# Cross-attention of a two-layer decoder: the context's norm moved into the key and value weights

**Profile.** The page is one execution under the profiler, slowest core; times in us unless marked ns, Lnnn a source line. Parts: engine busy times, 40 slices in busy tenths (PEclk is TensorE's granted clock), DMA queues, the critical chain, the costliest instruction groups (busy, mean ns, idle before and its releaser), DMA issues. The chain is left out here.

```text
span 2136.3 us, 61112 instructions
## 1 busy us (share of the span) xinstructions
PE 1843.8 (86%) x21586; PEld 1357.6 (64%) x21586; DVE 1382.6 (65%) x3373; ACT 1012.0 (47%) x2025; POOL 1010.8 (47%) x1077
## 2 busy tenths in 40 slices
PE   7999979997999499948887599999999999984664
PEld 4677758886888377736565367676676767652332
DVE  3777765775877544425555367777777767655998
ACT  2555543442111034425555245555555555534997
POOL 1333331221777624368662245656565655642433
PEclk8999997998999699969999599999999999986766
DMA  6311117993211299643430101010101010001111
GB/s 189 107 35 36 35 33 259 330 330 131 67 51 51 74 311 283 196 131 109 122 101 17 51 25 36 27 36 27 36 27 36 26 38 25 21 9 31 59 59 43
DMA packets 157246, 192.98 MB, mean 90 GB/s; under 512 B 27987, under 2 KB 140758, under 8 KB 157157
## 3 DMA queue, kind: packets, MB, share of 16 engines
q1 hardware_dynamic: 146885, 189.20, 28.2%
q0 software_dynamic: 10272, 2.62, 0.6%
HBM read 140.91 MB, written 77.51 MB: 102 GB/s over the span
## 5 line engine op out<-in xcount | busy, mean ns | idle before, releaser
L3020 DVE TENSOR_REDUCE xa_kq<-xa_A 100x4 f32<-100x1444 f32 x128 | 212.6, 1661 | 156.7 <-PE xa_A L2688 156.7
L2847 ACT ACTIVATE xa_prob<-xa_A 121x1600 f32<-121x1600 f32 x96 | 144.5, 1505 | 232.7 <-PE xa_A L2715 232.7
L2923 POOL TENSOR_TENSOR xa_prob<-xa_prob,xa_exp_bias 121x1600 f32<-121x1600 f32 x64 | 228.9, 3576 | 40.7 <-ACT xa_prob L2847 40.7
L1438 POOL DMA_INDIRECT slot_rows<-rt_x_again,rt_slot_u x150 | 155.3, 1035 | 67.6 <-issue 62.4
L2948 POOL TENSOR_TENSOR xa_o_rstd<-xa_o_var,xa_power 100x1 f32<-100x1 f32 x32 | 17.8, 557 | 237.9 <-DVE xa_o_var L3060 237.9
L2715 PEld LDWEIGHTS xa_A<-xa_q2T,xa_kqT 17*121 17x121 f32 x3072 | 92.3, 184 | 45.9 <-issue 28.9
L2688 PE MATMUL xa_A<-xa_kqT 16*100 16x361 f32 x1024 | 112.3, 508 | 6.8 <-ACT xa_prob L2847 6.8
L1685 POOL DMA_INDIRECT contrib<-ex_y,ex_place_u x64 | 62.4, 975 | 115.3 <-ACT ex_y L1737 102.5
L2715 PE MATMUL xa_A<-xa_q2T,xa_kqT 17*121 17x100 f32 x3072 | 108.5, 278 | 4.8 <-DVE xa_kq L3020 4.2
L2632 PE MATMUL xa_C<-xa_wk,xa_rows_T 128*121 128x256 f32 x384 | 103.8, 409 | 1.7 <-ACT xa_rows_T L2827 1.7
L2632 PE MATMUL xa_C<-xa_wv,xa_rows_T 128*121 128x256 f32 x384 | 100.7, 399 | 0.0
(11 more groups left out here) (355 smaller groups left out, 4967.2 us busy)
## 6 DMA issues: line engine op xcount, KB each, us to landing
ex_w<-in_w13T SPq DMA_DIRECT2D x64, 352.0 KB
contrib<-xs_zero SPq DMA_DIRECT2D x30, 640.0 KB
la_rows<-contrib SPq DMA_DIRECT2D x16, 1200.0 KB
xs_ctxT<-in_ctxT SPq DMA_DIRECT2D x32, 512.0 KB
xa_rows_t<-in_ctx SPq DMA_DIRECT2D x96, 121.0 KB
ex_w<-in_w2T SPq DMA_DIRECT2D x64, 176.0 KB
slot_rows<-xs_zero SPq DMA_DIRECT2D x32, 272.0 KB
ex_x_t<-slot_rows SPq DMA_DIRECT2D x64, 136.0 KB, 4.4
```

Of the source, the lines that this page charges most:

```text
L1438: nc.gpsimd.indirect_dma_start(slot_rows, bass.IndirectOffsetOnAxis(slot_u[:, k, n:n + 1], 0), x_again[:, k, :], None, bounds_check=SLOTS ...
L2847: nc.scalar.activation(prob[:, n, :].rearrange("p (h a) -> p h a", h=HPG), A[:ROWS, :, 0:G * T], ACT.Exp, scale=EXP_SCALE).then_inc(exp_re ...
L2923: nc.gpsimd.tensor_tensor(chunk, chunk, exp_bias[:, n, :].unsqueeze(1).to_broadcast([ROWS, HEADS, T]), ALU.mult).then_inc(biased, 1)
L3020: nc.vector.tensor_reduce(kq[:T, k, NCH, 4 * j:4 * j + 4, DH:DH + 1].rearrange("p h o -> p (h o)"), A[:T, :, 0:src_len], axis=AXIS_X, op=A ...
```

**Old kernel.**

| | before |
|---|---|
| median of 3 runs | 2140.83 us (2139.06 to 2141.72) |
| the profiled execution's own time | 2138.05 us |
| its span in the trace | 2136.3 us |
| busy over the whole span | PE 1843.8, DVE 1382.6, ACT 1012.0, POOL 1010.8 us |
| busy from 1387 to 1473 us, inside the stage's loop | PE 85.39, DVE 62.33, ACT 48.28, POOL 50.92 us; granted TensorE clock 1.00 |
| busy from 1190 to 1220 us, the stage's start | PE 13.80, DVE 12.77, ACT 5.76, POOL 6.74 us; granted TensorE clock 0.60 |
| one turn of the loop (start of one `score` 0 to the next, 1502.23 to 1523.80 us) | 21.57 us |

**Task.**

```python
def _L1_xattn_ref(decoder_hidden, encoder_output, Wqkv, Wout, b_out, Wgate, b_gate, gamma, beta):
    ...
    residual = decoder_hidden
    q_in = _layernorm(decoder_hidden, gamma, beta)
    kv_in = _layernorm(encoder_output, gamma, beta)
    q = q_in @ Wqkv[:D_MODEL].T
    k = kv_in @ Wqkv[D_MODEL:2 * D_MODEL].T
    v = kv_in @ Wqkv[2 * D_MODEL:].T
    ...
    q = _rope(q, cos[:L_q], sin[:L_q])
    k = _rope(k, cos[:L_kv], sin[:L_kv])
    scores = jnp.einsum('bhqd,bhkd->bhqk', q, k) * SCALE
    scores = scores + _temporal_bias(L_q, L_kv)[None, None, :, :]
    attn = jax.nn.softmax(scores, axis=-1)
    attended = jnp.einsum('bhqk,bhkd->bhqd', attn, v)
    ...
    attended = attended @ Wout.T + b_out
    gate = jax.nn.sigmoid(attended @ Wgate.T + b_gate)
    return gate * attended + (1.0 - gate) * residual

x = _layernorm(x + _L0_attn_ref(...))
x = _layernorm(x + _L0_xattn_ref(...))
x = _layernorm(x + _L0_ffn_ref(...))
x = _layernorm(x + _L1_attn_ref(...))
x = _layernorm(x + _L1_xattn_ref(x, ctx_1024, ...))
x = _layernorm(x + _L1_ffn_ref(...))
```

**Patch.** Writing the context's norm as (row - mean) * rstd * gamma + beta, the change puts each factor elsewhere. Before the loop gamma is multiplied into the key and value weights (`wkv`), and the mean over the rows of each column is taken off them (a matmul with a constant matrix, then a subtraction), so that the product with raw context rows has the mean removed. rstd goes per batch into the rotation tables (`cos_r`, `sin_r`, on GpSimd) and into the scale of the values' copy out of PSUM on ScalarE. beta times the key weights becomes a rotated table `k_bias`, which GpSimd adds to the keys of every batch (`add_key_bias`, 3 x 16 x 16 elements a row); beta times the value weights goes through the output weights into the two output biases, before the loop. The transposed context comes straight from DRAM in a second layout, `ctx_cols`, by one more DMA per batch; the row-wise load stays, for mean and variance. Only the queries' lot is still normalised, transposed and copied. In the orders, ScalarE's `normalise` and GpSimd's `raise_power` go to the end of the turn, `finish_rope` goes ahead of `raise_power`, and `turn_kq` 2 goes ahead of `attend` 1, so that one `turn_kq` instead of two is behind it. The filling of `kq` goes from VectorE to GpSimd.

```diff
...
         bo_wide = s.sb("bo_wide", [P, KC, T])
+        beta_wide = s.sb("beta_wide", [P, KC, ROWS])
+        bvT = s.sb("bvT", [P, KC, T])
+        part = s.sb("part", [P, P])
+        wkv = s.sb("wkv", [P, KC, 2 * D])
+        k_bias = s.sb("k_bias", [ROWS, NCH, HEADS, DH])
+        cos_r = s.sb("cos_r", [ROWS, 2, LOTS, H2])
+        sin_r = s.sb("sin_r", [ROWS, 2, LOTS, H2])
...
+        x_n = s.sb("x_n", [ROWS, 2, D])
...
+        rstd = s.sb("rstd", [ROWS, 2, LOTS])
+        nmean = s.sb("nmean", [ROWS, 1])
...
+                def columns(b):
+                    k = b[1] % 2
+                    sp.wait_ge(v_done, at(b, 2, -2))
+                    sp.dma_start(rows_T[:, k, :, 0:src_len], w["ctx_cols"][b[0] * 2 + b[1]]).then_inc(cols_loaded[k], 16)
+
...
                 rows((0, 0))
+                columns((0, 0))
...
+                    if has(3):
+                        columns(later(b, 3))
...
-                pe.wait_ge(wide_ready, 1)
+                pe.wait_ge(gained, 2 * KC)
+                pe.wait_ge(part_set, 1)
+                for c in range(KC):
+                    last = nc.tensor.matmul(A[:, 0, :], part[:], wkv[:, c, :], start=(c == 0), stop=(c == KC - 1))
+                last.then_inc(meaned, 1)
+                pe.wait_ge(wide_ready, 2)
+                for i in range(KC):
+                    for c in range(KC):
+                        last = nc.tensor.matmul(A[:, 2, i * T:(i + 1) * T], wv[:, c, i * P:(i + 1) * P], beta_wide[:, c, 0:T],
+                                                start=(c == 0), stop=(c == KC - 1))
+                for c in range(KC):
+                    last = nc.tensor.matmul(A[:ROWS, 1, 0:D], beta_wide[:, c, :], wk[:, c, :], start=(c == 0), stop=(c == KC - 1))
                 for i in range(KC):
                     for c in range(KC):
                         last = nc.tensor.matmul(C[i][:, 0:D], woT[:, c, i * P:(i + 1) * P], wg[:, c, :], start=(c == 0), stop=(c == KC - 1))
@@ -2611,19 +2640,19 @@
                     last = nc.tensor.matmul(C[2][:T, 0:D], bo_wide[:, c, :], wg[:, c, :], start=(c == 0), stop=(c == KC - 1))
                 last.then_inc(fused, 1)
                 pe.wait_ge(fused_sb, 1)
+                for c in range(KC):
+                    last = nc.tensor.matmul(A[:T, 3, :], bvT[:, c, :], wog[:, c, :], start=(c == 0), stop=(c == KC - 1))
+                last.then_inc(fused, 1)
+                pe.wait_ge(folded, KC)
+                pe.wait_ge(fused_sb, 2)
...
                 def turn_rows(b):
                     k = b[1] % 2
                     pe.wait_ge(normed, at(b, 1, 1))
+                    pe.wait_ge(kqT_ready, at(later(b, -1), G, G))
                     for c in range(KC):
-                        if c == 0:
-                            pe.wait_ge(kqT_ready, at(later(b, -1), G, G))
-                        else:
-                            pe.wait_ge(dg_ready, at(later(b, -4), 1, 1))
-                        for n in range(LOTS):
-                            o = n * STEP if n < NCH else src_len
-                            last = nc.tensor.transpose(C[1 + c][:, o:o + ROWS], rows_n[:, k, n, c * P:(c + 1) * P], ident[:ROWS, :ROWS])
-                        last.then_inc(turned, 1)
+                        last = nc.tensor.transpose(C[1][:, c * ROWS:(c + 1) * ROWS], x_n[:, k, c * P:(c + 1) * P], ident[:ROWS, :ROWS])
+                    last.then_inc(turned, 1)
...
                 def keys_first(b):
-                    pe.wait_ge(rowsT_ready, at(b, KC, KC))
+                    pe.wait_ge(cols_loaded[b[1] % 2], loads_of(b, 1))
                     pe.wait_ge(q2_ready, at(later(b, -2), 1, 1))
                     pe.wait_ge(kqT_ready, at(later(b, -1), G, 3))
-                    project(C[0], 0, b, 0, wk)
-                    project(C[0], D, b, 1, wk).then_inc(projected, 1)
+                    project(C[0], 0, b, 0, wkv[:, :, 0:D])
+                    project(C[0], D, b, 1, wkv[:, :, 0:D]).then_inc(projected, 1)
 
                 def keys_last_and_queries(b):
                     pe.wait_ge(rowsT_ready, at(b, KC, KC))
-                    project(C[1], 0, b, 2, wk)
+                    project(C[1], 0, b, 2, wkv[:, :, 0:D])
                     project(C[1], D, b, NCH, wq).then_inc(projected, 1)
 
...
-                    project(C[0], 0, b, 0, wv)
-                    project(C[0], D, b, 1, wv).then_inc(v_done, 1)
...
-                    project(C[1], 0, b, 2, wv).then_inc(v_done, 1)
+                    project(C[1], 0, b, 2, wkv[:, :, D:2 * D]).then_inc(v_done, 1)
...
-                        pe.wait_ge(summed, at(b, 1, 1))
+                        pe.wait_ge(kq_ready, at(b, 1, 1))
...
-                    if rows_between:
-                        pe.wait_ge(rowsT_ready, at(later(b, 3), KC, KC))
-                    else:
-                        pe.wait_ge(dg_ready, at(later(b, -1), 1, 1))
+                    pe.wait_ge(dg_ready, at(later(b, -1), 1, 1))
...
                         turn_kq(later(b, 2), 1)
+                    if has(2):
+                        turn_kq(later(b, 2), 2)
                     if has(0):
                         attend(b, 1)
                     if has(2):
-                        for j in range(2, G):
-                            turn_kq(later(b, 2), j)
+                        turn_kq(later(b, 2), 3)
...
                 def rows_out(b):
                     k = b[1] % 2
                     act.wait_ge(v_done, at(later(b, -2), 2, 2))
+                    act.wait_ge(turned, at(b, 1, 1))
                     for c in range(KC):
-                        act.wait_ge(turned, at(b, KC, c + 1))
-                        nc.scalar.activation(rows_T[:, k, c, :], C[1 + c][:, 0:WIDE], ACT.Identity,
+                        nc.scalar.activation(rows_T[:, k, c, src_len:WIDE], C[1][:, c * ROWS:(c + 1) * ROWS], ACT.Identity,
                                              scale=gamma[:, c:c + 1], bias=beta[:, c:c + 1]).then_inc(rowsT_ready, 1)
...
+                    act.wait_ge(turned, at(later(b, -2), 1, 1))
+                    nc.scalar.activation(x_n[:, k, :], rows_t[:, k, NCH, :], ACT.Identity, scale=rstd[:, k, NCH:LOTS],
+                                         bias=shift[:]).then_inc(normed, 1)
...
+                    act.wait_ge(rstd_ready, at(b, 1, 1))
+                    for n in range(2):
+                        last = nc.scalar.activation(v1[:, k, n, :, 0:DH], C[0][:ROWS, n * D:(n + 1) * D].rearrange("p (a d) -> p a d", d=DH),
+                                                    ACT.Copy, scale=rstd[:, k, n:n + 1])
+                    last.then_inc(v_ready, 1)
...
+                    nc.scalar.activation(v1[:, k, 2, :, 0:DH], C[1][:ROWS, 0:D].rearrange("p (a d) -> p a d", d=DH), ACT.Copy,
+                                         scale=rstd[:, k, 2:3]).then_inc(v_ready, 1)
...
@@ -2889,8 +2918,6 @@
                         values_first(later(b, 1))
                     if has(-1):
                         y_out(later(b, -1))
-                    if has(3):
-                        normalise(later(b, 3))
                     if has(0):
...
                     if has(2):
                         for j in range(1, G):
                             kq_out(later(b, 2), j)
+                    if has(3):
+                        normalise(later(b, 3))
...
+                nc.gpsimd.memset(part[:], 1.0 / D).then_inc(part_set, 1)
                 nc.gpsimd.memset(v1[:], 1.0).then_inc(v_set, 1)
+                nc.gpsimd.memset(kq[:], 0.0).then_inc(cleared, 1)
+                pool.wait_ge(cleared, 1)
+                nc.gpsimd.memset(kq[:, :, 0:NCH, :, DH:DH + 1], -1.0).then_inc(cleared, 1)
...
+                def add_key_bias(b):
+                    k = b[1] % 2
+                    if b[1] == 0:
+                        pool.wait_ge(steps_done, 3)
+                    pool.wait_ge(summed, at(b, 1, 1))
+                    keys = kq[:, k, 0:NCH, :, 0:DH]
+                    nc.gpsimd.tensor_tensor(keys, keys, k_bias[:], ALU.add).then_inc(kq_ready, 1)
+
                 def raise_power(b):
+                    k = b[1] % 2
                     pool.wait_ge(var_ready, at(b, 1, 1))
                     pool.wait_ge(normed, at(later(b, -1), 1, 1))
-                    nc.gpsimd.tensor_tensor(nmean[:], nothing[:], mv[:, :, 0], ALU.subtract)
-                    nc.gpsimd.tensor_tensor(rstd[:], var[:], power[:], ALU.pow).then_inc(rstd_ready, 1)
+                    pool.wait_ge(v_ready, at(later(b, -2), 2, 2))
+                    nc.gpsimd.tensor_tensor(nmean[:], nothing[:], mv[:, NCH:LOTS, 0], ALU.subtract)
+                    nc.gpsimd.tensor_tensor(rstd[:, k, :], var[:], power[:], ALU.pow).then_inc(rstd_ready, 1)
                     pool.wait_ge(rstd_ready, at(b, 1, 1))
-                    nc.gpsimd.tensor_tensor(shift[:], nmean[:], rstd[:], ALU.mult).then_inc(shift_ready, 1)
```

(107 more changed lines are left out.)

**After the run.** Change in run time: +4.8%.

| | before | after |
|---|---|---|
| median | 2139.84 us (2137.69 to 2143.98, 8 runs) | 2243.89 us (2239.59 to 2248.42, 8 runs) |
| ratio to before | | 1.0483, 95% interval 1.047 to 1.0496 |
| span of the profiled execution | 2136.3 us | 2242.3 us |
| busy over the span | PE 1843.8, DVE 1382.6, ACT 1012.0, POOL 1010.8 us | PE 1895.5, DVE 1413.5, ACT 961.9, POOL 1177.3 us |
| one turn of the loop | 21.57 us through most of it | 26.1, 26.1 and 22.9 us, over and over |

The kernel became slower by 104 us. GpSimd is busy for 166 us more, far more than the 32 x 1.82 us of the new addition.

What follows compares the result with a forecast made beforehand. The prediction held that TensorE, busy 99% of a 21.57 us turn, and VectorE arrive together at the transposed scores, so little is gained: 2140.8 - 3 (loop) + 5 (start) gives about 2143 us, range 2132 to 2151.

Steps and rivals of the forecast that it cites:

- it just fits and costs nothing: GpSimd in the loop: keys' table adds about 1.75 us a turn, second bias ends 1521.7 before its product's start, no cost.
- The transposes taken off TensorE: Loop, between score 0 and transposed scores: six of eight row transposes removed, about 0.1 us a turn gained, -3 us overall.
- The strongest opposing case: Loop: TensorE's queue sets the turn, 0.7 us a turn gained in full, 20 us less, 2123 us; chance of faster 0.25.
- The start of the stage: Before the loop: added setup moves first row transposes from 1209.00 to 1216, shorter first turns return 2 us: +5 us.
- The sum: Whole kernel: 2140.8 - 3 (loop) + 5 (start of the stage), about 2143 us.

**Why the prediction was wrong.**

The main cause: the change moved GpSimd's power of the variance, which everything on the queries waits for, behind GpSimd's second bias (its multiplication of the second chunk of exponentials), and there it meets VectorE's bias of the third chunk, a multiplication of two SBUF operands. GpSimd makes no progress on it until that bias has ended: the power takes 4.08 us instead of 1.02. Normalisation and transposes come late, TensorE idles 1.7 us a turn, and its granted clock then falls: the first keys' projection takes 3.4 to 3.8 us instead of 1.99 in two turns out of three. With the power put back ahead of the rotation's sum and all else of the change kept, the kernel took 2147.7 us instead of 2243.9; with VectorE's bias exchanged for a reduction of one SBUF operand and equal length, the power took 1.03 us at the same place, and the loop of the 32 batches (from the first tanh of the gate to the last) 658.5 us instead of 750.2.

The Trainium skill has the rule on its page "SBUF — State Buffer", section "Who interferes with whom": a VectorE instruction with two SBUF inputs contends with a GpSimd instruction that reads SBUF, and the order of issue decides which of the two is blocked. On what contends the traces agree: the power took 4.08 us with the bias of two SBUF operands next to it, and beside the reduction of one GpSimd's residual kept its 0.73 us. The order isn't that of the rows: the power begins at 1520.69, 1.40 us ahead of the bias's row at 1522.09, and is the one held up all the same.

- **GpSimd: "it just fits and costs nothing". This is the step that failed.** The forecast was that the addition of the keys' table (1.75 us) only delays GpSimd's second bias, which still ends before TensorE's product needs it. There it was right (1.82 us for the addition; the bias ends at 1520.59, its product starts at 1521.35). It didn't place what the diff moves behind that bias: power, mean and shift, 1.4 us by the rows of before, with ScalarE's normalisation and TensorE's transposes hanging on them. It also took GpSimd's durations as the same wherever they stand. In the kernel before, GpSimd was idle from 1521.0 to 1528.3 us of its trace, just when VectorE's maxima and bias ran (1521.6 to 1525.0), so its turns show no stretched power:

```profile
1528.28 0.56 POOL L2948 TENSOR_TENSOR xa_o_rstd<-xa_o_var,xa_power 100x1 f32<-100x1 f32 x1 [7.26 <-DVE xa_o_var L3060]
```

Cost: 92 us in the loop, of which 34 us are the wait and 58 us the lower clock; with twelve needless transposes in TensorE's wait the clock stayed at 1.00 and the kernel took 2188.3 us. The 1.82 us of the addition are part of this: they push the power from just ahead of the bad stretch into it, and without the addition the kernel took 2147.9 us. The forecast gave slower a chance of 0.32, but named no way in which the loop could lose.
- **The transposes taken off TensorE: gain of 0.1 us a turn.** The forecast was that VectorE's maxima set the turn and the transposed scores start a little sooner behind them. The direction and the reason were right, the size was a third: with the power put back early a turn is 21.54 us instead of 21.57 (one trace each), and the transposed scores start right behind the maxima, with 0.35 us of waiting for them. Six of eight transposes a batch, 0.7 us of TensorE, are worth 0.03 us a turn, since VectorE arrives as late as TensorE did. The strongest opposing case, a gain of 20 us because TensorE's queue sets the turn, did not occur in any run.
- **The start of the stage: 5 us longer (the first transposes 7 us later, 2 us given back by shorter first turns).** From GpSimd's filling of `v1` to the first tanh it is 13 us longer in the kernel after, 11 us with the power early. The first transposes come 8.0 us later, close to the forecast, but nothing was given back. A part is read from the trace and was not tried: VectorE's first two products of gamma and weights take 5.47 us and end with GpSimd's filling of `kq` (3.52 us, moved to GpSimd by the change), and the next two take 0.60 us. By the first scores the delay is 6.2 us; the other 7 us come up to the first tanh, where the granted clock from 1250 to 1275 us is 0.64 instead of 1.00. Without the addition of the keys' table the first scores come 4.8 us later than before, the start is 5.0 us longer and the clock there is 0.97. So the loss of the first turns comes with the addition; how much of it is GpSimd's longer way to the keys and how much the clock stays open.
- **The sum.** The stage, from the filling of `v1` to the last tanh, took 105 us more (851.2 - 746.0): 13 are the start, 34 the wait and 58 the clock. The forecast had 5, 0 and 0, and took 3 off.

**What to carry to other kernels.**

When a diff moves an instruction in an engine's order, follow it to its new place and look at what the neighbour engines run there; for GpSimd look for VectorE instructions with two SBUF operands, and also for the instruction ahead of them. If something has to stand there, let it be what nobody waits for: with the power put back early, a table product took 3.30 us there instead of 0.22 and cost nothing. And price a wait of TensorE with the clock behind it: here each us of waiting cost 1.7 us more (58 to 34).

**What the runs showed of the hardware.**

- GpSimd is shut out before the instruction with two SBUF operands begins in the trace. In the kernel after, the power starts at 1520.69, 0.18 us behind the maxima ahead of that instruction, and would have ended at 1521.7, ahead of the bias at 1522.09; it ended at 1524.78. An early turn of the same trace shows the edge:

```profile
1297.74 1.02 POOL L2984 TENSOR_TENSOR xa_rstd<-xa_var,xa_power 121x4 f32<-121x4 f32 x1
...
1298.84 2.40 POOL L2986 TENSOR_TENSOR xa_shift<-xa_nmean,xa_rstd 121x1 f32<-121x1 f32 x1
```

The maxima started at 1297.80 and the bias ran from 1299.38 to 1301.19. The power, begun 0.06 us ahead of the maxima, got through. The shift, begun 0.54 us ahead of the bias, would have needed 0.19 us; it ended at 1301.24, just behind the bias. Two instructions of 0.2 us that began 0.03 and 0.04 us behind the start of the maxima (1505.46 with the power put back early, 1520.55 in the kernel after) were not held up either; one that began 0.06 us behind it (1276.26 in the kernel after) took 3.42 us. That VectorE claims the way as soon as the bias stands next in its queue is a reading that fits these rows and is not shown; no run took the maxima away.

- VectorE can be the one that is slowed: its mix of the output, which has two SBUF operands, took 0.99 us when GpSimd's residual began 0.02 us ahead of it, and 0.42 us in the kernel before, where GpSimd was idle. That it is the same contention the other way round was read from the rows and not tried.

```profile
1525.37 0.73 POOL L3004 TENSOR_TENSOR xa_less<-xa_bo,xa_x_res 100x256 f32<-100x256 f32 x1
1525.39 0.99 DVE L3108 SCALAR_TENSOR_TENSOR xa_dif<-xa_th,xa_dg 100x256 f32<-100x256 f32 x1
```

- With TensorE idle for 0.33 us ahead of the queries' transposes (twelve needless transposes put in) or 0.61 us (the keys' table left out) its granted clock in the loop was 1.00. With 1.71 us idle there it was 0.88 to 0.94 over stretches of 86 us, and projections ran at the pace of 1.2 GHz in two turns of three. Why in just two of three stays open.
